# An attention, memory and expert kernel: row statistics and modulation reordered at the start, loads and scatters moved across a stage boundary

**Profile.** How to read it: one execution, slowest core, us unless ns; L and a number is a source line. 1 busy time by engine, 2 the same in 40 slices (tenths; PEclk the granted TensorE clock), 3 DMA queues, 4 the chain that set the end, 5 groups by cost and what they waited for, 6 DMA issues and landing times. The chain is left out here.

```text
span 2014.4 us, 35848 instructions
## 1 busy us (share of the span) xinstructions
PE 1912.0 (95%) x12372; PEld 1701.4 (84%) x12372; DVE 1060.1 (53%) x2271; ACT 830.3 (41%) x1660; POOL 943.9 (47%) x670
## 2 busy tenths in 40 slices
PE   5899999999999996899999999799999999999996
PEld 3778888888888885677778786699999999999996
DVE  5777777777777776556777667412212212221221
ACT  3556666666666663545444434211111111121211
POOL 3656665666666563036667656642222222222222
PEclk8999999999999998899999999999999999999998
DMA  5111111111111102211111110177777787777774
GB/s 202 55 33 49 36 37 32 35 35 35 43 40 35 34 30 82 95 35 48 43 42 43 42 32 1 53 258 255 252 264 243 245 270 252 257 252 265 254 246 126
DMA packets 104557, 235.84 MB, mean 117 GB/s; under 512 B 20708, under 2 KB 84923, under 8 KB 96064
## 3 DMA queue, kind: packets, MB, share of 16 engines
q1 hardware_dynamic: 79936, 222.58, 31.4%
q0 software_dynamic: 24576, 12.69, 4.1%
HBM read 196.66 MB, written 78.45 MB: 137 GB/s over the span
## 5 line engine op out<-in xcount | busy, mean ns | idle before, releaser
L1818 POOL DMA_INDIRECT out_rows<-c_y,c_x x128 | 178.8, 1396 | 496.7 <-DVE c_y L1788 463.5
L1800 DVE TENSOR_TENSOR c_gT<-bank,c_sil 128x480 f32<-128x480 f32 x128 | 84.2, 658 | 546.8 <-PE bank L1714 535.2
L1691 POOL DMA_INDIRECT slots<-b_row,b_index x224 | 254.9, 1138 | 170.7 <-issue 111.5
L1714 PE MATMUL bank<-c_gT,c_w 128*128 128x160 f32 x1536 | 222.8, 302 | 4.6 <-DMA c_w<-in_e2T 4.4
L1714 PE MATMUL bank<-c_xT,early 128*128 128x160 f32 x1536 | 215.7, 301 | 0.5 <-ACT c_xT L1768 0.5
L1714 PEld LDWEIGHTS bank<-c_gT,c_w 128*128 128x128 f32 x1536 | 210.5, 190 | 6.7 <-DVE c_gT L1800 4.2
L1714 PE MATMUL bank<-c_xT,c_w 128*128 128x160 f32 x1536 | 213.9, 299 | 0.0
L1714 PEld LDWEIGHTS bank<-c_xT,early 128*128 128x128 f32 x1536 | 212.1, 192 | 0.8 <-ACT c_xT L1768 0.8
L1714 PEld LDWEIGHTS bank<-c_xT,c_w 128*128 128x128 f32 x1536 | 210.4, 190 | 0.0
L1775 ACT ACTIVATE c_sil<-bank 128x480 f32<-128x480 f32 x128 | 73.0, 570 | 248.0 <-PE bank L1714 248.0
L426 POOL TENSOR_TENSOR last_row<-last_row,a_e 128x256 f32<-128x256 f32 x33 | 54.4, 1648 | 151.8 <-DVE a_e L786 130.6
(11 more groups left out here) (312 smaller groups left out, 4914.6 us busy)
## 6 DMA issues: line engine op xcount, KB each, us to landing
early<-in_e1T SPq DMA_DIRECT2D x32, 1536.0 KB, 6.9
c_w<-in_e1T SPq DMA_DIRECT2D x32, 1536.0 KB
c_w<-in_e2T SPq DMA_DIRECT2D x64, 768.0 KB, 9.0
c_x<-slots SPq DMA_DIRECT2D x64, 200.6 KB, 2.8
slots<-a_fill SPq DMA_DIRECT2D x16, 642.0 KB, 3.8
a_x_in<-in_x SPq DMA_DIRECT2D x32, 128.0 KB, 2.1
xT_tiles<-a_xT SPq DMA_DIRECT2D x32, 128.0 KB, 1.7
swaT_tiles<-a_swaT SPq DMA_DIRECT2D x32, 128.0 KB, 1.7
```

Of the source, the lines that this page charges most:

```text
L1691: pool.indirect_dma_start(out=T["slots"], out_offset=bass.IndirectOffsetOnAxis(ap=index[:, t, k:k + 1], axis=0), in_=row[:, t, :], in_offs ...
L1714: return nc.tensor.matmul(out, lhsT, rhs, start=first, stop=last, skip_group_check=True)
L1800: dve.tensor_tensor(flat(gT[p][:, g * H:(g + 1) * H, :]), psum[2 + 2 * g][:, 0:H * CAP], flat(sil[:, g * H:(g + 1) * H, :]), ALU.mult).the ...
L1818: pool.indirect_dma_start(out=T["out"], out_offset=bass.IndirectOffsetOnAxis(ap=token, axis=0), in_=y[:, h, :], in_offset=None, bounds_che ...
```

**Timings so far.**

- time, median of 3 runs: 2013.22 us (2011.7 to 2013.83)
- the profiled execution: 2016.13 us, span 2014.4 us
- PE busy: 1912.0 us (95%)
- DVE, ACT, POOL busy: 1060.1 (53%), 830.3 (41%), 943.9 us (47%)
- mean granted TensorE clock: 0.978

**Reference program.**

```python
sa, ca, ga, sb, cb, gb = split(silu(c) @ wmod, 6)       # 256 values each
ga, gb = (sign(g) * max(abs(g), 0.25) for g in (ga, gb))
h = layernorm(x) * (1 + ca) + sa
# attention layer: 64 memory rows ahead of h, 4 heads, window 128
swa = window_attention(concat(mem, h)) @ wo.T
# one step of gradient descent of an MLP (256 -> 1024 -> 256) towards swa
upd = (1 - alpha) * params - theta * grad(0.5 * sum((mlp(concat(mem, h)) - swa) ** 2))
om  = mlp(upd, concat(mem, h))
x = x + ga * (sigmoid(swa @ lin1.T) * swa + sigmoid(om @ lin2.T) * om)
# experts: 64 of them, 8 for each row, at most 160 rows each, and a shared one
h = layernorm(x) * (1 + cb) + sb
x = x + gb * (shared(h) + sum_over_top8(weight * expert(h)))
```

**Change tried.**

- Stage 1 loads the first 512 rows of `x` and computes their statistics ahead of tile 0's scores; before, this came after tile 0's softmax. The loads at the start are in another order, and the bias rows `b1row` and `b2row` have semaphores of their own.
- The product that makes the modulation vector is done in three parts, the third one in tile 1. The clamps of its gates move to the start of stage 2. Tile 0's value product comes after its hidden layer, its `h` is made on VectorE in place of GpSimd, and `w2T` is split in two halves.
- `HELD` goes from 4 to 3: stage 2 scatters three levels of the last chunk, and stage 3 the other five. Stage 2 loads the slot rows of expert 0; the last chunk's base rows are stored at the start of stage 3.
- Stage 3 issues the load of `w2` of the expert before ahead of the load of the expert's `w1`; before, it came behind it.

```diff
-HELD = TOPK // 2
+HELD = 3
...
-        MOD_BANK = (7, 0, 7)
+        MOD_BANK = (7, 0, 6)
...
+            sp.dma_start(cond[:], T["c"]).then_inc(S("cond_in"), 16)
             sp.dma_start(wqk[:], T["wqkT"]).then_inc(S("wqk_in"), 16)
-            sp.dma_start(cond[:], T["c"]).then_inc(S("cond_in"), 16)
-            sp.dma_start(wv_raw, T["wvT"]).then_inc(S("wv_in"), 16)
+            load_chunk(0)
             for k in range(DC):
                 sp.dma_start(dW1T[:, k, :], T["w1T"][:, k, :]).then_inc(S(f"w1_in{k}"), 16)
+            sp.dma_start(wv_raw, T["wvT"]).then_inc(S("wv_in"), 16)
             sp.dma_start(b1row[:], T["b1row"]).then_inc(S("b1row_in"), 16)
-            for j in range(3):
-                sp.dma_start(wmod[j], T["wmod"][:, :, j * CH:(j + 1) * CH]).then_inc(S(f"wmod_in{j}"), 16)
-            load_chunk(0)
-            sp.dma_start(x_in[1][:], x_rows[0:P, :]).then_inc(S("x_in1"), 16)
+            sp.dma_start(wmod[0], T["wmod"][:, :, 0:CH]).then_inc(S("wmod_in0"), 16)
             sp.dma_start(dW2[:].rearrange("p k n -> p (k n)"), T["w2T"].rearrange("p k n -> p (k n)"))\
               .then_inc(S("w2T_in"), 16)
-            sp.dma_start(b2row[:], T["b2row"]).then_inc(S("b1row_in"), 16)
+            sp.dma_start(x_in[1][:], x_rows[0:P, :]).then_inc(S("x_in1"), 16)
+            for j in (1, 2):
+                sp.dma_start(wmod[j], T["wmod"][:, :, j * CH:(j + 1) * CH]).then_inc(S(f"wmod_in{j}"), 16)
             sp.dma_start(woT[:], T["woT"]).then_inc(S("wo_in"), 16)
+            sp.dma_start(b2row[:], T["b2row"]).then_inc(S("b2row_in"), 16)
...
             step(0, 0)
+            load_chunk(5)
+            sp.wait_ge(S("mod_mm"), 2)
+            load_chunk(4)
+            step(1, 1)
             sp.wait_ge(S("mod_mm"), 3)
-            load_chunk(4)
-            sp.wait_ge(S("stats"), 1)
-            load_chunk(5)
-            step(1, 1)
-            for c in (6, 7):
-                sp.wait_ge(S("stats"), c - 1)
-                load_chunk(c)
+            load_chunk(6)
+            sp.wait_ge(S("stats"), 6)
+            load_chunk(7)
...
+                if known(n, 1):
+                    wait_past(pool, S("hT_mm"), 2 * n)
+                    wait_past(pool, S("h_low"), n)
+                    pool.tensor_tensor(h[:], zb[:], sg[:], ALU.mult).then_inc(S("h"), 1)
...
+                    weight_high("wv_in", flat(wv_raw), flat(wv[0][:]))
                 if known(n, 1):
+                    act.wait_ge(S("v_mm"), n + 1)
+                    wait_past(act, S("o_mm"), n)
+                    act.copy(v[:, p, :], bank(1, D)).then_inc(S("v"), 1)
...
+                dve.wait_ge(S("stats"), c + 1)
+                for t in range(c * TPC, (c + 1) * TPC):
+                    ins = dve.bn_aggr(moments[:, t, :], stats[:, t, :])
+                ins.then_inc(S("moments"), 1)
...
-            def clamps():
-                dve.wait_ge(S("mod_copied"), 3)
-                scale_of(4)
-                for j, g in enumerate((2, 5)):
-                    dve.scalar_tensor_tensor(out=clamp[:, j, :], in0=mod[:, g, :], scalar=-1.0, in1=mod[:, g, :],
-                                             op0=ALU.mult, op1=ALU.max).then_inc(S("clamped"), 1)
-                    dve.wait_ge(S("clamped"), 3 * j + 1)
-                    dve.tensor_scalar(clamp[:, j, :], clamp[:, j, :], 0.25, None, ALU.max)
-                    dve.tensor_scalar(mod[:, g, :], mod[:, g, :], 0.0, 2.0, ALU.is_ge, ALU.mult)\
-                       .then_inc(S("clamped"), 1)
-                    dve.wait_ge(S("clamped"), 3 * j + 2)
-                    dve.scalar_tensor_tensor(out=mod[:, g, :], in0=mod[:, g, :], scalar=-1.0, in1=clamp[:, j, :],
-                                             op0=ALU.add, op1=ALU.mult).then_inc(S("clamped"), 1)
-                dve.wait_ge(S("clamped"), 6)
-                dve.memset(peak[:], 0.0).then_inc(S("mod"), 1)
...
+                    if not known(n, 2):
+                        modulation(2)
...
+                    weight_low(3, flat(wv_raw), (flat(wv[0][:]), flat(wv[1][:])))
+                    dve.wait_ge(S("b1row_in"), 16)
...
+                if known(n, 1) and not known(n, 2):
+                    statistics(4)
+                elif known(n, 2) and not known(n, 3):
+                    statistics(6)
+                    statistics(7)
                 dve.wait_ge(S("prob_exp"), n + 1)
                 wait_past(dve, S("prob"), n)
                 dve.reciprocal(prec[:], psums[:]).then_inc(S("prec"), 1)
                 if first:
-                    statistics(0)
-                    deviations(0, (0,), 1)
                     modulation(0)
                     dve.wait_ge(S("mod_copied"), 1)
-                    scale_of(1)
+                    dve.tensor_scalar(mod[:, 1, :], mod[:, 1, :], 1.0, None, ALU.add).then_inc(S("mod_scale"), 1)
+                    dve.wait_ge(S("sg"), 1)
+                    dve.tensor_tensor(h[:], zb[:], sg[:], ALU.mult).then_inc(S("h"), 1)
                     dve.wait_ge(S("mod_scale"), 1)
-                elif not known(n, 2):
-                    statistics(3)
-                    statistics(4)
-                elif not known(n, 3):
-                    statistics(6)
-                    statistics(7)
-                elif not known(n, 4):
-                    deviations(1, range(1, CHUNKS), CHUNKS)
...
                     modulation(1)
-                    modulation(2)
-                    weight_low(4, flat(dW2[:]), (flat(w2T[0][:]), flat(w2T[1][:])))
                 for g in range(2):
+                    if first:
+                        weight_low(4 + g, halves(dW2)[g], (halves(w2T[0])[g], halves(w2T[1])[g]))
                     dve.wait_ge(S("hT_high"), 2 * n + g + 1)
...
-                else:
-                    clamps()
-                    statistics(1)
-                    statistics(2)
-                if known(n, 1) and not known(n, 2):
+                if first:
+                    for c in (1, 2, 3):
+                        statistics(c)
+                    dve.wait_ge(S("b2row_in"), 16)
+                elif not known(n, 2):
                     statistics(5)
+                elif known(n, 3) and not known(n, 4):
+                    deviations(1, range(1, CHUNKS))
...
-            weight_low(1, flat(wv_raw), (flat(wv[0][:]), flat(wv[1][:])))
+            statistics(0)
+            deviations(0, (0,))
             tiles(dve, body)
...
-                wait_past(pe, S("probT_lo"), n)
-                pe.wait_ge(S("xT_low"), n + 1)
-                if first:
-                    pe.wait_ge(S("w_low"), 1)
-                for k in range(DC):
-                    ins = mm_split(nc, bank(1, D), cut(xTs, slice(None), k, slice(None)),
-                                   cut(wv, slice(None), k, slice(None)), k == 0, k == DC - 1)
-                ins.then_inc(S("v_mm"), 1)
+                if not first:
+                    values(n)
+                if known(n, 1) and not known(n, 2):
+                    modulations((2,))
...
                 if first:
-                    pe.wait_ge(S("w_low"), 3)
-                    hidden_layer(n, 0, (0, 1))
+                    for k in range(DC):
+                        pe.wait_ge(S("w_low"), k + 1)
+                        hidden_layer(n, 0, (k,))
                 else:
                     hidden_layer(n, 0, (1,))
+                if known(n, 1) and not known(n, 2):
+                    pe.wait_ge(S("mod_copied"), 3)
                 hidden_layer(n, 1, (0, 1))
                 if first:
+                    values(n)
                     modulations((0,))
...
-                    modulations((1, 2))
+                    modulations((1,))
...
-                    pe.wait_ge(S("mod_copied"), 3)
-                    pe.wait_ge(S("w_low"), 4)
+                    pe.wait_ge(S("mod_copied"), 1)
                 for k in range(HC):
                     if k % 4 == 0:
                         pe.wait_ge(S("hT_low"), 2 * n + k // 4 + 1)
+                        if first:
+                            pe.wait_ge(S("w_low"), 4 + k // 4)
...
-            store(CHUNKS)
-            sp.wait_ge(S("base_out"), 16 * CHUNKS)
+            sp.wait_ge(S("row_out"), (CHUNKS - 1) * LIST)
+            sp.wait_ge(S("level0"), 16 * TPC)
+            sp.dma_start(first_rows(buf), slot_rows(T, 0)).then_inc(S("x_first"), 16)
+            sp.wait_ge(S("base_out"), 16 * (CHUNKS - 1))
             sp.wait_ge(S("w1_first"), 16)
+            sp.wait_ge(S("x_first"), 16)
...
-            scatter(CHUNKS, buf["last_row"], buf["last_index"], range(HELD))
-            pool.wait_ge(S("row_out"), (CHUNKS - 1) * LIST + 16 * TPC * HELD)
+            scatter(CHUNKS, buf["last_row"], buf["last_index"], range(HELD), lambda k: S(f"level{k}"))
+            pool.wait_ge(S("row_out"), (CHUNKS - 1) * LIST)
+            for k in range(HELD):
+                pool.wait_ge(S(f"level{k}"), 16 * TPC)
...
+            def clamps():
+
```

(157 more changed lines are left out.)

**After the run.** Faster: a run takes 1.6% less time than it did.

The changed kernel takes 1979.82 us (median of 8 runs, 1979.22 to 1982.06) against 2013.22 us before (2010.18 to 2014.86). The ratio is 0.9837, with a 95% interval of 0.9826 to 0.9848: 33.4 us less by the medians. The forecast was 1990 us, between 1982 and 2000 us.

The account below looks back on a forecast made before the run. The prediction took TensorE as the bound outside the places where it idles. Gains of 13 us (tile 0), 8 us (boundary) and 2 us (stage 3 loads) sum to 23 us, so about 1990 us, between 1982 and 2000 us.

Parts of the forecast that it names:

- 13 for tile 0: Start of the kernel, tile 0: shorter VectorE waits and earlier row statistics, less added delays, gain 13 us.
- 8 for the boundary: Boundary of stages 2 and 3: fewer scatters and expert 0's rows already loaded cut TensorE's 12.75 us idling by 8 us.
- 2 for the weight loads: Stage 3: the earlier `w2` load removes most of 4.1 us of TensorE's waits, counted as 2 us.
- TensorE is the bound everywhere else: Whole kernel outside the counted idle places: TensorE sets the time, so gains there move the end by about as much.
- 6.1 (wait for the bias row): Tile 0: VectorE's wait of 6.14 us for the bias row loaded last is dropped.
- 10.7 (row statistics and inverse square root): Tile 0: statistics and inverse square root leave the path to tile 1 and run while weights land, gain 10.7 us.
- 4 (scores that stand behind the statistics, weights that land later): Tile 0: estimated loss of about 4 us, from scores behind the statistics and first MLP weights that land later.
- 5.1 us for four scatters: End of stage 2: four scatters less before the barrier, 1.28 us apart, save 5.1 us.
- 3.0 us for rows that are there already: Start of stage 3: expert 0's rows, already loaded, save the 3.0 us from issue to use.
- The gates' clamps at the start of stage 2: Start of stage 2: the moved clamps fall into a wait for loads and cost nothing.
- GpSimd's four more scatters in stage 3: Stage 3: the added scatters stand before the first adds, which have slack; no cost was put in the sum.

**Why the prediction was right in direction and too small.**

**Main cause.** The kernel became 33.4 us faster (2013.22 to 1979.82 us, ratio 0.9837) because TensorE waits less in four places. Of the 36.7 us between the two profiled executions, 13.0 us lie in tile 0, 9.1 us in tiles 1 to 3, 8.8 us at the boundary of stages 2 and 3, and 6.2 us in the experts. The forecast was a gain of 23 us, as 13 for tile 0, 8 for the boundary and 2 for the weight loads, on the premise that TensorE is the bound everywhere else. That premise failed: in tile 3 TensorE waited for VectorE, which the sum put at nothing, and the edit that ends this wait gave 5.4 us alone. The last term was too small as well: for its 2 us the order of the loads gave 5.4 us alone, and 10.7 us in the changed kernel.

**What was missed: tile 3.** The change also moves the inverse square root of the 28 later tiles from the middle of tile 3 to its end. Before, VectorE spent 108.86 to 117.83 us on it while the gradient sums, which free the memory banks that TensorE's products go to, stood behind it. TensorE waited 4.1 us for those sums and 0.7 us for a copy behind them, and between the two its granted clock was 0.52 (118.65 to 121.94 us), so that 18 transposes took 3.7 us and not the 2.1 us of the changed kernel. These 6.3 us make up most of the difference between the tile's 28.7 us and the 22.0 to 22.3 us of its neighbours. That edit alone, in the kernel before, brought the tile to 22.1 us at a granted clock of 1.00, gave 2.1 us back in the next one, and made the kernel 5.4 us faster (ratio 0.9973, 0.9957 to 0.9988). The edit stands in the diff, but the prediction costed only the tile in which it had counted idle time. The lengths of the first tiles, read from the starts of one product, would have shown it.

**Tile 0 came out at its forecast size, in part by luck.** The sum was 6.1 (wait for the bias row) + 10.7 (row statistics and inverse square root) - 4 (scores that stand behind the statistics, weights that land later), so 13 us, and tile 1 starts 13.0 us earlier. The two timelines show three pieces on this path. First, tile 0's softmax reciprocal comes 2.8 us earlier (22.42 to 19.66 us), for 6.1 - 4 = 2.1 us in the sum; the reason given for the 4 us is borne out, as this reciprocal came 2.4 us earlier still, at 17.25 us, when the statistics were put back behind it. Second, from the reciprocal to tile 1's modulated rows it is 4.9 us and not 12.3 us: 7.4 us gained, and not 10.7, as VectorE now waits 1.65 us there for a product of TensorE and makes `h` in 1.23 us. Third, from the modulated rows to tile 1's first product it is 11.3 us and not 14.1 us. These 2.9 us were in no term: TensorE makes four products for the modulation vector there (1.88 us, granted clock 1.00) and not eight (5.68 us, granted clock 0.63), and the third part of the vector is left to tile 1. So what the second piece lacked was filled by a third that the sum did not have, which no run isolates. Alone, in the kernel before, a separate semaphore for the second bias row brought tile 1 forward by 3.9 us, and the early statistics by 8.95 us. That these add up to 12.9 us does not show that they are the whole of the 13.0 us. Differences of about 1 us are not resolved either: with the same code up to there, tile 1 started at 48.81 to 49.97 us in three profiles.

**What made the chain long.** The prediction took 10.7 us as the price of the chain, the row statistics and the inverse square root of the first 512 rows. It is 4.4 us of work: in the changed kernel the same operations take 4.4 us, from 7.66 to 12.06 us. The rest is three operations of 2.2 us in place of 0.17, each started beside a GpSimd product of 128x1024. Put back at its old place in the changed kernel, where `h` is no longer a GpSimd product, the chain took 4.45 us and the kernel 1982.28 us (ratio 0.9841), within the interval of the full change (0.9826 to 0.9848). So the early place, which alone in the kernel before gave 11.5 us, is worth little once GpSimd's products are away; no run takes only the products away. The Trainium skill, on the page "SBUF — State Buffer", section "Who interferes with whom", says that a VectorE instruction with two inputs in SBUF contends with a GpSimd instruction that reads SBUF, that one in a 2-port mode contends with GpSimd too, and that whoever issues first holds the shared ports for the whole instruction. The trace agrees: the three slow operations of the kernel before (2.19 to 2.27 us) end within 0.02 us of GpSimd's products, and the row statistics, beside a GpSimd product in the run with the chain put back, are not slowed (four in 1.37 us).

**The boundary.** 5.1 us for four scatters and 3.0 us for rows that are there already were forecast, 8.8 us came. TensorE's idle time fell by 9.1 us, from 12.75 to 3.63 us. By the timelines 5.1 us of it are the four scatters, 2.4 us the way from the last scatter to expert 0's rows (7.59 to 5.21 us, for the 3.0 us forecast), and 1.6 us a shorter stop of GpSimd ahead of the last chunk's third scatter (2.94 to 1.31 us), which was in no term. No run separates these parts. Their sum is seen in other profiles too: from the first instruction of stage 2 to expert 0's rows it took 512.3 to 514.6 us in five kernels with the old boundary and 503.7 to 504.9 us in three with the new one.

**The weight loads.** The term was sized by the 4.1 us of waits that the list of one execution shows, cut to 2. The order alone made the kernel before 5.4 us faster (ratio 0.9973, 0.9962 to 0.9985), and the old order in the changed kernel cost 10.7 us (ratio 0.989 against 0.9837). The mechanism was right and the size was not. The two loads are issued one behind the other, `w1` at 1502.04 and `w2` at 1502.56 us in one expert of the kernel before. `w2` lands 9.0 us after its issue (median) and is used at 1512.18 us, so it has some 0.6 us to spare, and a later issue becomes a wait; `w1` is used only at 1515.49 us. In the changed order `w1` lands 8.4 to 8.6 us after its issue and has some 5 us to spare (issued at 1503.28 us in one expert, used at 1517.10 us). The Trainium skill, on the page "DMA: Bandwidth & Descriptors", section "Queues, rings and completion order", says that a DMA engine takes the descriptors of one ring in order. The trace fits that: `w1` (1536 KB) lands in 6.9 us when it goes first and in 8.4 to 8.6 us behind a `w2`, and `w2` (768 KB) behind a `w1` in 9.0 us.

By the traces the order is worth more in the changed kernel because the new boundary takes slack away. Expert 0's first products began 2.9 us behind the issue of its `w2` in the kernel before. With the rows ready at the barrier and the old order they began 0.7 us ahead of it, and 5.2 of the 10.6 us of waits in that run are expert 0's. The other six waits make 5.4 us, near the 4.1 us in six waits of the kernel before. Part of the 6.2 us in the experts belongs to the profiled execution of before, which was 2.9 us over its median: from expert 0's rows to the last transpose it took 685.4 us, three other profiles with the old order and the old boundary 679.7 to 681.4 us, the changed kernel 679.3 us, and the changed kernel with the old order 693.1 us.

**The rest of the forecast.** The gates' clamps at the start of stage 2 cost nothing that shows: the stage's first product with the matrix `b_before` comes 76.3 us behind its first instruction in both kernels. Nor do GpSimd's four more scatters in stage 3: in the changed kernel the experts follow each other at 10.54 us, with one wait of 0.5 us for a weight load. Left open are the 2.9 us in tile 1. TensorE waited 1.5 us there for tile 0's error before and does not after, but the tile's length lay between 25.1 and 28.1 us in all these kernels, and no run isolates what sets it.

**What to carry to other kernels.**

Before a change to the start of a loop is costed, list the lengths of the first iterations beside the steady one: an iteration that is 6 us longer than its neighbours is a term, also when its engine shows as busy. A chain of tiny VectorE operations should be placed where GpSimd has no long elementwise product, or the products moved, since each such meeting costs the rest of the product. Two loads that are issued at one time should go in the order of their use: the slack of the first one used counts, not the sum of the waits that one trace happens to show.

**What the runs showed of the hardware that was not expected.**

An operation on 128x4 values took 2.19 to 2.30 us when it started beside GpSimd's product of 128x1024, and 0.16 to 0.17 us without one, a thirteenth of that. And a shorter idle time did not keep TensorE's clock: two stretches of the changed kernel, at the boundary and behind it (us, busy time of PE, PEld, DVE, ACT and POOL, granted clock, DMA share, GB/s):

```profile
1277.00:1281.00 4.00, 0.37 (x4) 0.21 (x3) 1.38 (x2) 0.00 (x0) 0.00 (x0) 0.98 0.01 2
1282.00:1292.00 10.00, 9.86 (x54) 9.86 (x55) 0.93 (x2) 1.29 (x4) 7.56 (x9) 0.72 0.99 320
```

After 3.63 us of idling the granted clock was 0.72 in the mean of 10 us, so part of them at the lower of its levels (1.2 and 2.4 GHz). Before, behind 12.75 us of idling, it was 0.81 between 1313 and 1322 us. Expert 0's 48 products took 9.48 us after and 8.54 us before, in place of 6.68, so of the 9.1 us of idle time saved about 1 us was lost there. The other profiles agree: 3.63 to 5.91 us of idling at this boundary were followed by 8.25 to 9.81 us for these products, and 12.75 to 15.43 us by 8.22 to 8.79 us. Over the whole kernel the clock still gained: TensorE's busy time fell from 1912.0 to 1906.6 us with the same 12372 matmul instructions, at a mean granted clock of 0.984 and not 0.978.
